# A third buffer for the second norm's output, tile 15's residual and norm power issued earlier, other PSUM banks for the last products

## What was changed

y2, the output of the second norm, gets three buffers (index k % 3) where it had two, and the norm of tile k then waits for the experts' sum (`moe_high`) of tile k - 3 where it waited for that of tile k - 2. On DVE the residual, statistics and norm of tile 15's cross attention (`xat_out(15)` to `xat_layernorm(15)`) stand earlier, ahead of tile 14's choice and of the mix and sum of tile 13, and the tail behind them is put in another order. On POOL `xat_ln_power(15)` stands ahead of `moe_add(13)`, and `moe_ln_power(12)` ahead of `moe_add(14)`. On PE `moe_experts(13, 1)` stands ahead of `(14, 0)`, and `(15, 0)` ahead of `(15, 1)`. The banks of the last products are others. The order on ACT is as it was.

```diff
--- before.py
+++ after.py
@@ -49,23 +49,23 @@
     "w_out": "1",
     "w_m1": "3",
     "max_turn": "0733676753272014",
-    "probs": "1253375302654215141224305043056252132667606715514420064630475353",
-    "att_values": "7115176432677644",
-    "att_back": "2165553615073161",
-    "att_turn": "7556512500323114",
-    "att_project": "2150451511303176",
-    "ffn_turn": "2311103401270355",
-    "ffn_gate": "3135771537616652",
-    "ffn_up": "2751004754337761",
-    "ffn_down": "0456041034420435",
-    "xat_turn": "4766266562723700",
-    "xat_scores": "2701531432023504",
-    "xat_turn_probs": "6211666161324675",
-    "xat_values": "6764657031222315",
-    "moe_turn": "7031353722563024",
-    "moe_logits": "1046370767550127",
-    "moe_experts_0": "4765762352145340",
-    "moe_experts_1": "6230412652727353",
+    "probs": "1253375302654215141224305043056252132667606715514420064630475357",
+    "att_values": "7115176432677647",
+    "att_back": "2165553615073154",
+    "att_turn": "7556512500323154",
+    "att_project": "2150451511303152",
+    "ffn_turn": "2311103401270135",
+    "ffn_gate": "3135771537616137",
+    "ffn_up": "2751004754337575",
+    "ffn_down": "0456041034422535",
+    "xat_turn": "4766266562747000",
+    "xat_scores": "2701531432027350",
+    "xat_turn_probs": "6211666161325332",
+    "xat_values": "6764657031275332",
+    "moe_turn": "7031353722170336",
+    "moe_logits": "1046370767230337",
+    "moe_experts_0": "4765762352020051",
+    "moe_experts_1": "6230412652052140",
 }
 WEIGHTS = ("w_gru", "w_qkv", "w_kq", "w_ox", "w_ei", "w_ej", "w_up", "w_m0", "w_gate", "w_out", "w_m1")
 READER = {
@@ -232,7 +232,7 @@
         xat_l = sb("xat_l", [P, 2, 2])
         xat_pT = sb("xat_pT", [P, 2, P])
         y1b = sb("y1b", [P, 2, P])
-        y2 = sb("y2", [P, 2, P])
+        y2 = sb("y2", [P, 3, P])
         y2T = sb("y2T", [P, 2, P])
         top = sb("top", [P, 2, EXPERTS])
         moe_lg = sb("moe_lg", [P, 2, 2 * EXPERTS])
@@ -756,10 +756,10 @@
             xat_residual(15)
             xat_ln_power(14)
             moe_ln_power(11)
+            xat_ln_power(15)
             moe_add(13)
-            xat_ln_power(15)
+            moe_ln_power(12)
             moe_add(14)
-            moe_ln_power(12)
             moe_ln_power(13)
             moe_ln_power(14)
             moe_add(15)
@@ -1031,7 +1031,7 @@
             def moe_turn(k):
                 b = k % 2
                 after(pe, "xat_y2", k + 1)
-                turn("moe_turn", k, y2[:, b, :], "moe_xT_ps")
+                turn("moe_turn", k, y2[:, k % 3, :], "moe_xT_ps")
 
             def moe_logits(k):
                 b = k % 2
@@ -1582,13 +1582,13 @@
             moe_turn(14)
             xat_values(15)
             moe_logits(14)
+            moe_experts(13, 1)
             moe_experts(14, 0)
-            moe_experts(13, 1)
             moe_experts(14, 1)
             moe_turn(15)
             moe_logits(15)
+            moe_experts(15, 0)
             moe_experts(15, 1)
-            moe_experts(15, 0)
 
         @block.scalar
         def _(act):
@@ -2454,8 +2454,8 @@
 
             def xat_layernorm(k):
                 b = k % 2
-                after(dve, "moe_high", k - 1)
-                layernorm_apply(1, k, b, z[:, 1, b, :], y2[:, b, :], "xat_rs", "xat_y2")
+                after(dve, "moe_high", k - 2)
+                layernorm_apply(1, k, b, z[:, 1, b, :], y2[:, k % 3, :], "xat_rs", "xat_y2")
 
             def moe_top(k):
                 b = k % 2
@@ -2489,7 +2489,7 @@
                                                    ALU.mult, ALU.add).then_inc(S[done], 1)
 
                 after(dve, "moe_m1_ps", k + 1)
-                term(4, 0, y2[:, b, :], "moe_acc")
+                term(4, 0, y2[:, k % 3, :], "moe_acc")
                 after(dve, "moe_first", k + 1)
                 term(5, 1, first_half[:, b, :], "moe_acc")
                 after(dve, "moe_acc", 3 * k + 1)
@@ -2995,34 +2995,34 @@
             moe_stats(11)
             moe_weights(13)
             xat_reciprocal(15)
+            xat_out(15)
             moe_moments(11)
+            xat_stats(15)
+            moe_top(14)
+            xat_moments(15)
+            moe_choose(14)
             moe_layernorm(10)
-            moe_top(14)
+            moe_weights(14)
             moe_sum(12)
-            moe_choose(14)
-            xat_out(15)
-            moe_weights(14)
-            xat_stats(15)
+            xat_layernorm(15)
             moe_layernorm(11)
-            xat_moments(15)
+            moe_stats(12)
             moe_mix(13)
-            moe_stats(12)
-            xat_layernorm(15)
+            moe_top(15)
+            moe_moments(12)
             moe_sum(13)
-            moe_moments(12)
+            moe_choose(15)
             moe_stats(13)
+            moe_weights(15)
             moe_mix(14)
-            moe_top(15)
+            moe_moments(13)
             moe_layernorm(12)
-            moe_choose(15)
-            moe_moments(13)
-            moe_weights(15)
             moe_sum(14)
             moe_stats(14)
+            moe_layernorm(13)
             moe_moments(14)
-            moe_layernorm(13)
+            moe_mix(15)
             moe_layernorm(14)
-            moe_mix(15)
             moe_sum(15)
             moe_stats(15)
             moe_moments(15)
```

## What the kernel has to compute

```python
x = _layernorm(x + _L0_attn_ref(x, ...))                    # first norm, y1 in the kernel
x = _layernorm(x + _L0_xattn_ref(x, ctx_1024, ctx_1024, mask, Wq, Wk, Wv, bv))   # second norm, y2
x = _layernorm(x + _L0_ffn_ref(x, Wr, Wi, Wo))              # third norm, the output

# _L0_xattn_ref
w = softmax(qp @ kp.T / sqrt(N) + attn_mask);  return w @ vp
# _L0_ffn_ref: top 2 of 8 experts for each row
probs = softmax(xf @ Wr);  topk_p, topk_i = top_k(probs, 2)
out = sum over the two chosen e of  topk_p[e] * ((xf @ Wi[e]) @ Wo[e])
```

## The kernel as it stood

| | before |
|---|---|
| median of 3 runs | 227.07 us (226.71 to 227.5) |
| the profiled execution | 226.2 us, span 224.2 us |
| granted TensorE clock, mean | 0.994 |
| busy: PE / DVE / ACT / POOL | 93% / 82% / 77% / 63% |

### Profiler output for the unedited kernel

How to read it: one execution, slowest core, us unless ns; L and a number is a source line. 1 busy time by engine, 2 the same in 40 slices (tenths; PEclk the granted TensorE clock), 3 DMA queues, 4 the chain that set the end, 5 groups by cost and what they waited for, 6 DMA issues and landing times.

```text
span 224.2 us, 6948 instructions
## 1 busy us (share of the span) xinstructions
PE 207.9 (93%) x2170; PEld 173.5 (77%) x2170; DVE 184.0 (82%) x667; ACT 172.2 (77%) x663; POOL 140.7 (63%) x302
## 2 busy tenths in 40 slices
PE   7889999999999999999999999999998999998840
PEld 3569988998988799799778988798795898874310
DVE  3673775479879799987998999989997897999984
ACT  4799987986898796889699889986677867646730
POOL 5454545637568765777468766974648847548452
PEclk9999999999999999999999999999999999999997
DMA  4998645575732424002300464434560000000001
GB/s 101 258 263 196 175 112 127 142 163 115 178 110 52 105 55 108 0 7 49 108 1 16 107 165 107 121 99 107 139 151 7 6 24 15 16 0 1 12 24 35
DMA packets 33715, 20.05 MB, mean 89 GB/s; under 512 B 20496, under 2 KB 31248, under 8 KB 33680
## 3 DMA queue, kind: packets, MB, share of 16 engines
q1 hardware_dynamic: 32992, 19.35, 34.6%
q10 hardware_dynamic: 688, 0.26, 0.4%
HBM read 14.16 MB, written 5.24 MB: 87 GB/s over the span
## 4 chain that ended last, share of the span: by engine, by line
PE 57%; DVE 16%; ACT 9%; issue 7%; DMA 5%; SPq 4%; POOL 2%; POOLq 0%; DVEq 0%; ACTq 0%
PE ps L966 8%; PE ps L931 5%; PE ps L843 5%; PE ps L1048 5%; PE ps L898 4%; PE ps L920 4%; PE ps L989 4%; DMA k_stack<-qk_scratch 3%; PE ps L877 3%; PE ps L857 3%; PE ps L900 2%; DVE acc L2488 2%; PE ps L780 2%; PE ps L1029 2%; SPq L343 2%
## 5 line engine op out<-in xcount | busy, mean ns | idle before, releaser
L2373 DVE TENSOR_REDUCE neg_max<-ps 128x4 f32<-128x512 f32 x64 | 43.1, 677 | 4.9 <-PE ps L900 4.6
L1707 ACT ACTIVATE probs<-ps 128x512 f32<-128x512 f32 x64 | 38.5, 607 | 4.2 <-PE ps L920 3.9
L464 POOL TENSOR_TENSOR lrs<-mv,neghalf 128x1 f32<-128x1 f32 x48 | 26.6, 555 | 23.9 <-DVE mv L2418 8.4
L464 POOL TENSOR_TENSOR rs<-ss,neghalf 128x1 f32<-128x1 f32 x48 | 27.2, 569 | 21.3 <-ACT junk L1626 21.0
L966 PE MATMUL ps<-xT,guT 128*128 128x128 f32 x256 | 34.0, 276 | 0.0
L1048 PE MATMUL ps<-w_moe,y2T 128*128 128x512 f32 x64 | 32.6, 599 | 0.4 <-ACT terms L1786 0.4
L966 PEld LDWEIGHTS ps<-xT,guT 128*128 128x128 f32 x256 | 31.2, 192 | 0.3
L524 POOL TENSOR_SCALAR_AFFINE_SELECT probs<-probs 128x600 f32<-128x600 f32 x32 | 24.3, 760 | 7.5 <-ACT probs L1707 7.2
L898 PE MATMUL ps<-k_stack,q_stack 125*128 125x128 bf16 x256 | 24.9, 219 | 1.2 <-DMA k_stack<-qk_scratch 1.0
L920 PE MATMUL ps<-q_stack,k_stack 128*128 128x128 bf16 x256 | 24.8, 219 | 0.0
L920 PEld LDWEIGHTS ps<-q_stack,k_stack 128*128 128x128 bf16 x256 | 18.9, 99 | 3.8 <-issue 2.3
(11 more groups left out here) (156 smaller groups left out, 585.5 us busy)
## 6 DMA issues: line engine op xcount, KB each, us to landing
q_stack<-qk_scratch SPq DMA_DIRECT2D x48, 96.0 KB
k_stack<-qk_scratch SPq DMA_DIRECT2D x48, 96.0 KB
qk_scratch<-qk_parts SPq DMA_DIRECT2D x16, 192.0 KB, 2.7
ctx_sb<-in_ctx_dram SPq DMA_DIRECT2D x4, 256.0 KB, 3.7
qk_scratch<-qk_parts SPq DMA_DIRECT2D x16, 64.0 KB, 2.6
out_dram<-x_all SPq DMA_DIRECT2D x16, 64.0 KB, 1.6
x_all<-in_x_dram SPq DMA_DIRECT2D x2, 256.0 KB, 3.1
raw<-in_L_ffn_Wi_dram SPq DMA_DIRECT2D x1, 512.0 KB, 5.4
```

The source lines that it names most:

```text
L464: nc.gpsimd.tensor_tensor(dst, src, neghalf[:], ALU.pow).then_inc(S[rsd], 1)
L1707: nc.scalar.activation(probs[:, b, n, :, :], view("probs", 4 * k + n), ACT.Exp, scale=HD ** -0.5).then_inc(S["att_p"], 1)
L2373: nc.vector.tensor_reduce(neg_max[:, b, QUARTER * n:QUARTER * n + QUARTER], view("scores", 4 * k + n), AX_X, ALU.max, negate=True).then_in ...
```

## Measured

The kernel now needs 0.72% more time.

The changed kernel takes 228.47 us in the median (227.36 to 228.87), the kernel before 226.59 us (225.45 to 227.5) in the runs beside it. The ratio is 1.0072, with a 95% interval from 1.0051 to 1.0092: slower by about 1.6 us, 1.2 to 2.1.

A forecast was written before the change was run, and what follows sets the result against it. The prediction took one chain to set the end: tile 14's moments, its power, tile 15's moe_add, mix, sum, norm and store. 0.5 + 0.4 + 0.3 - 0.2 + 0.2 = 1.2 us, plus perhaps 0.1 to 0.2, gave 228.4 us, range 227.5 to 229.2.

The forecast's parts named there:

- The main cause: Chain at the end, tile 14's power ahead of tile 15's moe_add: tile 15's second term near 220.4 instead of 219.41 us.
- That more haste for tile 15 buys nothing where the end is set: Tile 15's y2 about 0.9 us and scaled experts about 0.5 us earlier, without gain at the end.
- The bank wait: On TensorE, xat_turn(15) waits in bank 0 for moe_scale(12); tile 14's residual on DVE comes some 0.5 us later.
- The power ahead of moe_add(14): On POOL, moe_ln_power(12), 0.55 us, stands ahead of moe_add(14); tile 14's mix should wait about 0.4 us.
- Tile 13's norm ahead of tile 14's moments: On DVE, tile 13's norm moves ahead of tile 14's moments and makes them 0.3 us later.
- The closer interleaving gives back 0.2 us: Closer interleaving, ahead of the end of tile 14's moments, gives back perhaps 0.2 us.
- Tile 14's norm between mix and sum: At the end, tile 14's norm, now between mix and sum, adds about 0.2 us.
- waits not found: An allowance of perhaps 0.1 to 0.2 us for waits the prediction did not find.

## Looking back

### Why the kernel got slower, and which steps of the forecast held

The forecast was 228.4 us, slower by about 1.3 us; measured were 228.47 us against 226.59 us, by the ratio 1.6 us slower (1.2 to 2.1). That the two times nearly meet is in part luck: the forecast was counted from 227.07 us, the median of three runs of the kernel before, and the trace of the end shows 1.85 us lost.

**The main cause** was forecast and held. The kernel's end is one chain: tile 14's moments on DVE, their power on POOL, then tile 15's `moe_add` on POOL, then tile 15's mix, sum and norm. The change pulled tile 15 forward but left that power ahead of tile 15's add in POOL's fixed order, and it made tile 14's moments 1.79 us later, counted from the scaling of tile 12. From the end of those moments to tile 15's second term it is 1.89 us before and 1.89 us after, so the whole delay goes to the end. Tile 15's scaled experts lay ready for 2.1 us (218.32 to 220.43 us) while POOL waited for the moments of another tile and took their power; in the kernel before they lay ready for 0.1 us. With only those two calls of POOL exchanged the last norm came 1.22 us earlier in the trace, and the kernel took 1.004 times the time of before (1.0017 to 1.0063) instead of 1.0072.

**That more haste for tile 15 buys nothing where the end is set** held. The forecast had its second norm 0.9 us and its scaled experts 0.5 us earlier; they were 0.57 us and 0.19 us earlier. Neither mattered, by the wait above.

**The bank wait** held, and was larger than said: 0.73 us at tile 14's residual and 0.68 us at tile 13's weights, against a forecast of 0.5. Tile 15's `xat_turn` is in bank 0 as before; the change moved tile 12's products for experts 0 to 3 from bank 5 into that same bank just ahead of it, and the turn, which has nothing else to do with tile 12, had to wait until ScalarE had read them. The wait held up everything behind it on TensorE, in particular the turn of tile 14's probabilities, and DVE found no other work in its fixed order: 0.67 us of idleness appeared ahead of tile 14's residual. With this turn in a free bank the residual came 0.61 us earlier and the last norm 0.46 us. With the new banks alone on the old kernel, tile 14's moments were 0.69 us later and the kernel took 1.0046 times as long (1.0019 to 1.0074). The kernel waits by bank and not by address; the page "PSUM — Partial Sum Buffer" of the Trainium skill, section "PSUM bank collisions raise a hardware error", asks for that, since two engines in the same part of one bank at once are an error. No run here touched one bank from two engines at once.

**The power ahead of moe_add(14)** held: 0.4 us forecast, 0.38 us measured as the longer distance between two terms of tile 14's mix, 0.63 us in place of 0.25. With the add put first again, in a kernel that also had tile 15's turn in a free bank and tile 15's add ahead of tile 14's power, the distance was 0.27 us, the last norm came 0.44 us earlier than without this third edit (0.09 us of it at tile 15's weights, named below), and the kernel took 0.999 times the time of before (0.997 to 1.001).

**Tile 13's norm ahead of tile 14's moments** was forecast at 0.3 us and cost about 0.12. Its place in the timeline is 0.24 us long, but half of that was there before as a gap between tile 14's statistics and their moments: from the start of one to the start of the other it is 0.33 us before and 0.45 us after. This was read from the rows and not tried alone.

**"The closer interleaving gives back 0.2 us"** is the step that failed. The new order on DVE gave nothing back and lost about 0.6 us between tile 13's weights and tile 14's moments: the stretch grew from 8.24 to 9.35 us, and 0.38 and 0.12 us of that are the two terms just named. The steps from one start to the next show where. Two results are computed beside an addition of POOL that did not run there before: tile 14's weights took a step of 0.35 us in place of 0.15, and tile 15's weights 0.23 us in place of 0.14.

```profile
212.45 0.74 POOL L536 TENSOR_TENSOR term_pairs<-terms 128x256 f32<-128x256 f32 x1
...
212.79 0.43 DVE L2483 SCALAR_TENSOR_TENSOR moe_c<-moe_sel,moe_l,moe_e 128x8 f32<-128x8 f32 x1
```

Tile 15's residual now stands directly behind its own reciprocal, a step of 0.20 us where the reciprocal's was 0.07: no unrelated call covers the latency between them. These three make 0.42 us; the other 0.2 us is spread over small steps. One of the three was undone by an experiment: where POOL's addition for tile 14 ran earlier, the step of tile 15's weights was 0.14 us again. The rest is read from the rows.

**Tile 14's norm between mix and sum** was forecast at 0.2 us and cost 0.06: from tile 15's second term to the last norm it is 2.48 us before and 2.54 after. The sum has to wait for the last term of the mix anyway, and the norm mostly fills that time.

So the chain grew by 0.68 + 0.38 + 0.12 + 0.61 = 1.79 us up to tile 14's moments, and by 0.06 us behind it. The terms of the forecast erred in both directions: the interleaving was 0.8 us too favourable, three terms were 0.02 to 0.2 us too high, the bank wait was 0.2 us too low, and 0.1 to 0.2 us had been set aside for waits not found. With the turn's bank and the two orders on POOL mended, and all else of the change kept, the last norm is 0.25 us ahead of the kernel before in the trace, and its time cannot be told from that of before (a ratio of 0.999, 0.997 to 1.001: between 0.7 us gained and 0.2 us lost). That is what the third buffer, the new order on DVE, the exchanged products on TensorE and the other banks are worth together; they were not taken apart.

### What to carry to other kernels

Where every engine works through a fixed list, ask of each operation that is pulled forward what still stands ahead of its consumer in the queue of the next engine, and when that one's input comes: tile 15's data came earlier, but its add stood behind another tile's power. A bank or buffer given to an operation adds an edge to whoever read it last, on another engine and of another tile, so list for each new assignment the last reader and the time at which it is done. And before an order is called closer, look at what it takes away: the unrelated call between a result and its use, and the quiet neighbour on POOL while DVE works.

### What the runs showed of the hardware that was not expected

A norm on DVE (L2345, SBUF to SBUF) takes about 0.33 us, but 0.61 us when POOL's `moe_add` runs beside it. With `moe_add(15)` moved ahead of tile 14's power, the norm of tile 13 ran from 218.89 to 219.50 us against POOL's 218.70 to 219.42; in the changed kernel, with POOL idle, the same norm took 0.33 us:

```profile
219.40 0.33 DVE L2345 TENSOR_SCALAR x_all<-z,mv,lrs 128x128 f32<-128x128 f32 x1
```

With the exchange it ends 0.08 us behind POOL's operation. In the kernel before tile 14's norm did the same, 0.74 us long behind an addition of POOL from 218.12 to 218.84:

```profile
218.18 0.74 DVE L2345 TENSOR_SCALAR x_all<-z,mv,lrs 128x128 f32<-128x128 f32 x1 [0.44 <-POOL lrs L464]
```

The long norm is why tile 14's moments came 0.27 us later with that exchange, and part of why the exchange alone did not give back more. The Trainium skill, page "SBUF — State Buffer", section "Who interferes with whom", describes a pair of ports that VectorE and GpSimd share, held for a whole instruction by the one that has it, with `tensor_scalar` among the operations that can need it. The trace agrees in that the norm ends only once POOL's operation has; how much of the 0.28 us is that lock and how much another cause was not separated. The order of the two rows does not settle by itself who waits: with only tile 15's turn in another bank, a norm whose row starts 0.07 us ahead of POOL's was 0.60 us long, and in the kernel before the same norm, 0.14 us ahead, took 0.34 us.

The granted clock can fall in the last few microseconds, once TensorE waits for the tail of other engines. With tile 15's turn in a free bank and its add ahead of tile 14's power it was 0.50 between 216 and 218 us, and tile 15's four products took 2.94 us instead of 1.98 in the changed kernel:

```profile
214.18 2.94 PE L1048 MATMUL ps<-w_moe,y2T 128*128 128x512 f32 x4 [0.30 <-DVE acc L2488]
...
216.01 1.14 ACT L1786 ACTIVATE terms<-ps,moe_c 128x128 f32<-128x128 f32 x4 [1.11 <-DVE moe_c L2483]
```

Yet ScalarE's scaling of tile 15 still waited for its weights on DVE and not for TensorE (1.11 us, as in the changed kernel). The half that it reads stands first; all four products were done only at 217.12, 1.1 us after the scaling had begun. With the new banks and the old order of the two halves the fall cost about 1.4 us: the weights were ready at 217.06 and the scaling began at 218.56. So the exchange of the two halves, to which the forecast gave no worth, keeps the end from waiting where the clock falls. That is read from the traces; the exchange was not tried alone.
